# An adder convolution, a tanh attention and a spectral filter in one kernel: the maximum as the exponential's bias, joined products, and the score ahead of the adds

**Profile.** The page is one execution under the profiler, slowest core; times in us unless marked ns, Lnnn a source line. Parts: engine busy times, 40 slices in busy tenths (PEclk is TensorE's granted clock), DMA queues, the critical chain, the costliest instruction groups (busy, mean ns, idle before and its releaser), DMA issues.

```text
span 25195.3 us, 439070 instructions
## 1 busy us (share of the span) xinstructions
PE 21248.0 (84%) x168474; PEld 7358.0 (29%) x168474; DVE 21160.1 (84%) x18089; ACT 20756.4 (82%) x20079; POOL 19555.9 (78%) x17886
## 2 busy tenths in 40 slices
PE   7778888888888888888888888888888879999999
PEld 1212222222222222222222222222222224457777
DVE  9999999999999999999999999999999981111111
ACT  8879999999999999999999999999999899960000
POOL 8999999999999999999999999999999960000000
PEclk9999999999999999999999999999999999999999
DMA  0000000000000000000000000000000000011111
GB/s 10 1 2 2 2 4 2 4 2 4 2 4 2 2 4 2 4 1 4 2 4 2 4 2 4 2 4 2 4 2 3 2 19 19 23 30 44 44 43 42
DMA packets 239941, 225.16 MB, mean 9 GB/s; under 512 B 145454, under 2 KB 163630, under 8 KB 237774
## 3 DMA queue, kind: packets, MB, share of 16 engines
q1 hardware_dynamic: 237422, 195.96, 3.0%
q0 software_dynamic: 352, 0.07, 0.0%
HBM read 170.74 MB, written 16.86 MB: 7 GB/s over the span
## 4 chain that ended last, share of the span: by engine, by line
POOL 38%; DVE 29%; PE 18%; issue 12%; ACT 2%; POOLq 0%; DVEq 0%; DMA 0%; ACTq 0%; SPq 0%
POOL arena L583 38%; DVE arena L948 23%; PE xps L1251 9%; PE acc L1261 4%; DVE arena L875 4%; PE e_ps L1099 3%; PE acc L1086 2%; ACT arena L705 1%; DVE arena L861 1%; PE acc L1238 0%; DVE xps L920 0%; DVE arena L874 0%; POOLq L577 0%; PE xps L1207 0%; DVE arena L896 0%
## 5 line engine op out<-in xcount | busy, mean ns | idle before, releaser
L583 POOL TENSOR_SCALAR arena<-arena 128x1024 f32<-128x1024 f32 x17856 | 19541.6, 1125 | 1042.9 <-PE acc L1086 998.7
L948 DVE SCALAR_TENSOR_TENSOR arena<-xps,arena 128x992 f32<-128x992 f32 (+1 forms) x16000 | 18711.0, 1249 | 188.5 <-POOL arena L583 170.8
L705 ACT ACTIVATE arena<-arena 128x1024 f32 (+1 forms) x16384 | 17191.7, 1139 | 1677.3 <-PE e_ps L1099 1666.2
L1086 PE MATMUL acc<-arena 128*32 128x512 f32 x83456 | 10064.7, 609 | 3321.7 <-DVE arena L948 3310.1
L1099 PE MATMUL e_ps<-arena 128*32 128x512 f32 x65536 | 7910.7, 601 | 319.0 <-ACT arena L705 311.5
L1086 PEld LDWEIGHTS acc<-arena 128*32 128x32 f32 x83456 | 2418.0, 111 | 10551.8 <-DVE arena L948 6202.6
L1099 PEld LDWEIGHTS e_ps<-arena 128*32 128x32 f32 x65536 | 2036.2, 111 | 5352.6 <-issue 4216.4
L719 ACT ACTIVATE arena<-arena 128x1024 f32<-128x1024 f32 x3008 | 3258.6, 1142 | 238.1 <-PE acc L1086 238.0
L1018 DVE COPY arena<-xps 128x512 f32<-128x512 f32 x640 | 442.4, 691 | 3442.1 <-PE xps L1251 3441.8
L1251 PE MATMUL xps<-arena 128*128 128x512 f32 (+3 forms) x8192 | 2360.0, 438 | 19.7 <-issue 13.9
L781 ACT ACTIVATE arena<-xps 128x512 f32<-128x512 f32 x384 | 229.3, 597 | 2411.3 <-PE xps L1251 2411.3
(11 more groups left out here) (137 smaller groups left out, 1804.6 us busy)
## 6 DMA issues: line engine op xcount, KB each, us to landing
arena<-padded_filters SPq DMA_DIRECT2D x512, 256.5 KB, 3.1
arena<-in_x SPq DMA_DIRECT2D x32, 512.0 KB, 5.6
arena<-tokens_after_attention SPq DMA_DIRECT2D x17, 512.0 KB, 4.5
arena<-arena SPq DMA_DIRECT2D x16, 512.0 KB, 5.4
tokens_after_attention<-arena SPq DMA_DIRECT2D x16, 512.0 KB, 4.7
out<-arena SPq DMA_DIRECT2D x16, 512.0 KB, 4.2
arena<-in_L_ffn_M_phi_plus SPq DMA_DIRECT2D x16, 256.0 KB, 2.9
arena<-in_L_ffn_M_phi_minus SPq DMA_DIRECT2D x16, 256.0 KB, 3.4
```

The source lines that it names most:

```text
L583: last = v.tensor_scalar(slot_tile(un, s, q, grp).rearrange("p (h w) -> p h w", h=H), tap_of(src, p.base[q]), BIG, nw[:, c, p.base[q], o:o ...
L705: last = nc.scalar.activation(tring[:, (r % TRING) * GROUPS + j, :], kT[:, bass.ds(at, HW)], ACT.Tanh, bias=qT[:, bass.ds(at + (tile * P + ...
L948: last = v.scalar_tensor_tensor(here(t), there(xbuf(xk)), nw[:, c, tap, o:o + 1], here(t), ALU.max, ALU.add)
L1086: last = mm(acc[ROWS * grp:ROWS * (grp + 1), k * BANK:(k + 1) * BANK], hot, slot_tile(un, s, q, grp)[:, k * BANK:(k + 1) * BANK], start=Fa ...
```

**Starting point.**

- median of 3 runs: 25,200.63 us
- profiled execution / its span: 25,197.11 us / 25,195.3 us
- busy PE (TensorE) / DVE (VectorE): 21,248.0 / 21,160.1 us
- busy ACT (ScalarE) / POOL (GpSimd): 20,756.4 / 19,555.9 us
- GpSimd's last of 40 slices with work: 33rd
- chain that ended last: POOL 38%, DVE 29%, PE 18%, issue 12%

**Task.**

```python
# 1. adder convolution, twice (no multiplies), with batch norm, gate and residual
out[n,co,h,w] = -sum_k |patch(x) - w[co]|          # 128*9 terms
# 2. additive attention over the 1,024 positions, window of 3
h = tanh(q[:, :, None, :] + k[:, None, :, :] + bh)
e = einsum('bqkd,d->bqk', h, Wa[:, 0]) + ba[0]     # 1024 x 1024 scores
e = exp(e - max(e, axis=-1)); e = e * mask         # the maximum is over all, the mask keeps 3
a = e / (sum(e) + EPS);  out = einsum('bqk,bkd->bqd', a, inputs)
# 3. spectral filter: 16 causal filters, even and odd part, four lengths, each mixed by a matrix
out = sum over filters of (filter * u) @ M[k]
```

**Patch.** The subtraction of the maximum moves from VectorE's `score` to ScalarE, where it is the bias of the exponential, one activation for each of 8 tiles. `score` is called ahead of the slot's adds. In the last stage the even and odd positions of `acc` lie in one bank, so that a mixing product covers both; the 11 attention tiles there are spread over 6 images, not 4; the final add is in two halves.

```diff
-TAIL = 5
+TAIL = 7
-        SCORE = 5
+        SCORE = 4
     def stage(engine, image):
-            image(0, [(n - 2, 5), (n - 2, 6), (n - 2, 7)], None)
-            image(1, [(n - 1, 0), (n - 1, 1), (n - 1, 2)], n - 2)
-            image(2, [(n - 1, 3), (n - 1, 4), (n - 1, 5)], None)
-            image(3, [(n - 1, 6), (n - 1, 7)], None)
-            image(4, [], n - 1)
+            image(0, [(n - 2, 5), (n - 2, 6)], None)
+            image(1, [(n - 2, 7), (n - 1, 0)], None)
+            image(2, [(n - 1, 1), (n - 1, 2)], n - 2)
+            image(3, [(n - 1, 3), (n - 1, 4)], None)
+            image(4, [(n - 1, 5), (n - 1, 6)], None)
+            image(5, [(n - 1, 7)], None)
+            image(6, [], n - 1)
     # ScalarE, finish
-                nc.scalar.activation(expd[:, :, 0:3], of_image, ACT.Exp).then_inc(fin_act, 1)
+                at = parity(img)
+                for t in range(TILES):
+                    last = nc.scalar.activation(expd[:, t, 0:3], scores3[:, bass.ds(at * (TILES * 3) + 3 * t, 3)], ACT.Exp,
+                                                bias=minus_max[:, bass.ds(at * TILES + t, 1)])
+                last.then_inc(fin_act, 1)
     # VectorE, score
-                s.link(dve, v.tensor_scalar(m_cur, m_cur, col["ba"], None, ALU.subtract))
-                s.link(dve, v.tensor_reduce(e_cur, prod, AX.X, ALU.add))
-                s.link(dve, v.tensor_scalar(scores3[:, bass.ds(parity(img) * (TILES * 3) + 3 * k, 3)], e_cur, m_cur, None, ALU.subtract))
+                s.did(v.tensor_scalar(minus_max[:, bass.ds(parity(img) * TILES + k, 1)], m_cur, col["ba"], -1.0, ALU.subtract, ALU.mult))
+                s.did(v.tensor_reduce(scores3[:, bass.ds(parity(img) * (TILES * 3) + 3 * k, 3)], prod, AX.X, ALU.add))
     # VectorE, unit
+                    ended = ended_tile(s, att, hooks)
+                    if ended:
+                        score(*ended)
                     for k, q in enumerate(p.dve_quads):
                         ...
                         last.then_inc(dve_made, 1)
-                        ended = ended_tile(s, att, hooks)
-                        if k == 0 and ended:
-                            score(*ended)
     # TensorE, last stage
+            def positions(lo, hi):
+                k = lo // (HALF // 2)
+                return acc[:, k * BANK:(k + 1) * BANK].rearrange("p (a t) -> p a t", a=2)[:, :, lo - k * HALF // 2:hi - k * HALF // 2]
     # mix
-                    for par in range(2):
-                        for r, (lo, hi) in enumerate(SEGS):
-                            last = mm(acc[:, par * HALF + lo:par * HALF + hi], mf[:, k, odd, r, :], conv_out[:, n % 3, par, lo:hi],
-                                      start=False, stop=(n == NK - 1), skip_group_check=True)
+                    for r, (lo, hi) in enumerate(SEGS):
+                        last = mm(positions(lo, hi), mf[:, k, odd, r, :], conv_out[:, n % 3, :, lo:hi],
+                                  start=False, stop=(n == NK - 1), skip_group_check=True)
```

More of the change, by code:

```diff
@@ L173, in build @@
         colv = take(28)
-        scores3 = take(2 * TILES * 3)
+        scores3, minus_max = take(2 * TILES * 3), take(2 * TILES)
         expd = take(TILES, 4)
@@ L202, in build @@
         row = small[0:1, 8:40].rearrange("p (a b) -> p a b", b=4)
-        m_cur, e_cur = small[:, 40:41], small[:, 41:44]
+        m_cur = small[:, 40:41]
         s8, r8 = small[:, 44:52], small[:, 52:60]
@@ L646, in finish @@
                 act.sem_inc(act_turn, 1)
-                of_image = scores3[:, bass.ds(parity(img) * (TILES * 3), TILES * 3)].rearrange("p (t j) -> p t j", j=3)
-                nc.scalar.activation(expd[:, :, 0:3], of_image, ACT.Exp).then_inc(fin_act, 1)
+                at = parity(img)
[3 more added lines that the diff above has]
+                last.then_inc(fin_act, 1)
             def post(img, step):
@@ L1033, in image @@
                 dve.wait_ge(out_stored, (b + 1) * 16)
-                v.tensor_tensor(result.rearrange("p (t a) -> p t a", a=2), residual.rearrange("p (t a) -> p t a", a=2),
-                                acc[:, :].rearrange("p (a t) -> p t a", a=2), ALU.add).then_inc(result_ready, 1)
+                for k in range(BANKS):
+                    mine = slice(k * BANK, (k + 1) * BANK)
+                    last = v.tensor_tensor(result[:, mine].rearrange("p (t a) -> p t a", a=2), residual[:, mine].rearrange("p (t a) -> p t a", a=2),
+                                           acc[:, mine].rearrange("p (a t) -> p t a", a=2), ALU.add)
+                last.then_inc(result_ready, 1)
                 dve.wait_ge(result_ready, b + 1)
@@ L1237, in recent @@
                             for r, (lo, hi) in enumerate(SEGS):
-                                mm(acc[:, par * HALF + lo:par * HALF + hi], mu[:, tap, r, :], uT[:, src, 1 + lo - back:1 + hi - back],
-                                   start=(tap == 0 and r == 0), stop=False, skip_group_check=True)
+                                mm(positions(lo, hi)[:, par, :], mu[:, tap, r, :], uT[:, src, 1 + lo - back:1 + hi - back],
+                                   start=(par == 0 and tap == 0 and r < 2), stop=False, skip_group_check=True)
                 def filter_sums(n, par):
@@ L1271, in image @@
                     filter_sums(n, 1)
-                    if beside:
+                    if beside[1:]:
                         tanh_quad(*beside[1])
```

**After the run.** Faster: a run takes 2.6% less time than it did.

The kernel after takes 24,561.84 us (median of 3 runs, 24,561.35 to 24,563.59) against 25,200.63 us: a ratio of 0.9743, 95% interval 0.971 to 0.9775, so about 2.6% faster. The profiled execution's span is 24,560.0 us.

A forecast was written before the change was run, and what follows sets the result against it. GpSimd and VectorE together were taken to bound the convolution stage, TensorE the last stage. From 25,200 us, 420 came off for the convolutions and 290 for the last stage: 24,490 us, range 24,180 to 24,800.

The forecast's parts named there:

- its row, 963.5 us over 128 tiles: Last step of a score in the convolution stage: a VectorE subtraction on 3 elements per partition, 7.5 us each, to be deleted.
- the step from there to the end: Convolution stage: the 7.62 us between two adds hold up TensorE, which frees no ring buffers and stops GpSimd.
- some 930 us of VectorE time: VectorE time expected to go with the deleted subtraction, leaving a 1-element step and the 0.55 us reduction.
- up to 3.9 us a tile, about 450 us of VectorE time: Score ahead of the adds: VectorE waits for TensorE to take the last adder and tanh quads, over 115 tiles.
- 420 of them: Convolution gain counted from 480 us, with GpSimd's own work capping it at 1,043 us and ScalarE nearly full.
- 260 us for the joined products: Last stage, bound by TensorE: half the mixing instructions for the same columns, 0.5 us off each of 512 filters.
- 30 for the spreading of the tanh quads: Last stage: spreading the tanh quads was worth perhaps 30 us more.
- the 1.8 that I reckoned from the pace of the sums: Last stage: joined products of a filter take 1.8 us instead of 2.31, at the sums' 4.54 us for 2,560 columns.
- The way to be slower: New 1-element score step stalls like the old one, plus the 3.9 us wait: 25,360 us; slower had chance 0.03.

**Why the prediction was right, and where its terms were off.**

The prediction was 24,490 us with a range of 24,180 to 24,800, faster at 0.94; the kernel takes 24,561.84 us.

**The main cause.** Most of the time came from one VectorE instruction, a subtraction on 3 elements per partition at the end of each attention score. With that instruction alone rewritten as three 1-element ones, in the old kernel and the old place, the kernel went from 25,219.74 us, measured again beside it, to 24,701.16: 519 us. The prediction rested on its row, 963.5 us over 128 tiles, and on the step from there to the end: VectorE is held up, so TensorE frees no place in the ring of buffers that GpSimd fills for the convolutions, so GpSimd stops. The traces bear this out. Before, GpSimd stopped right behind the score, for more than 7 us at 79 of the 114 scores beside the convolutions; after, it made 432 instructions, three tiles, without a stop. The second part, 239 us, came from joining the mixing products of the last stage.

**What the instruction waited for.** The prediction gave no cause for its 7.5 us. The traces point to GpSimd. In the kernel before, by the timelines of VectorE and GpSimd:

```profile
12192.14 7.62 DVE L875 TENSOR_SCALAR arena<-arena 128x3 f32 x1 [0.15 <-DVE arena L874]
...
12354.01 10.90 DVE L875 TENSOR_SCALAR arena<-arena 128x3 f32 x1 [0.17 <-DVE arena L874]
```

```profile
12155.83 43.90 POOL L583 TENSOR_SCALAR arena<-arena 128x1024 f32<-128x1024 f32 x40 [5.69 <-PE acc L1086]
12208.54 157.44 POOL L583 TENSOR_SCALAR arena<-arena 128x1024 f32<-128x1024 f32 x144 [8.80 <-PE acc L1086]
```

The first subtraction ends at 12,199.76 us; GpSimd's row of 40 instructions without a pause between them ends at 12,199.73. The second ends at 12,364.91 us, one GpSimd instruction of 1.1 us ahead of the end of the row of 144 (12,365.98). Of the 114 subtractions beside the convolutions 27 end like the first, within 0.03 us behind the last instruction of such a row, and 83 like the second, behind the last but one. Only 4 end in the middle of a row, after 1.2 to 5.6 us. In the kernel after, the product of the attention weights waits like the first, by the same timelines:

```profile
12489.58 10.38 DVE L894 TENSOR_TENSOR arena<-arena 128x24 f32<-128x24 f32 x1
```

```profile
12464.93 35.00 POOL L585 TENSOR_SCALAR arena<-arena 128x1024 f32<-128x1024 f32 x32 [0.35 <-PE acc L1093]
```

They end at 12,499.96 and 12,499.93 us. In the last stage, where GpSimd has nothing to do, the same subtraction took 0.23 us in all 14 tiles:

```profile
L875 DVE TENSOR_SCALAR arena<-arena x14: 228/228/230, 20621.1 to 22531.4; 128x3 f32<-128x3 f32 x14
```

So these instructions mostly get through only when GpSimd's row of instructions runs out, and that comes about here because the ring fills while VectorE stands still. The Trainium skill, in "SBUF — State Buffer", section "Who interferes with whom", says that VectorE and GpSimd share a pair of SBUF ports, locked by whoever starts first, and that VectorE wants it for a `tensor_scalar` in a 2-port mode or for two SBUF inputs. The trace agrees on which instructions wait, although no row tells the mode: the 3-element subtraction and the product with two SBUF inputs waited, their forms on one element (0.21 us) or with an input in PSUM (0.18 us) did not. It differs on how long: the section has the loser wait until the other's instruction finishes, but 7.62 us are seven GpSimd instructions of 1.1 us, and 10.90 us are ten. It is not always so: in the kernel before, the maximum with zero behind the gate took 1.65 to 1.68 us in 12 of 15 images, with GpSimd's row going on behind it for five more instructions, and 8.2 to 13.3 us in the kernel after. What decides between the two is open.

**The wait was not all deleted.** I counted some 930 us of VectorE time as gone. Its busy time fell by 21,160.1 - 20,452.0 = 708 us. Two other instructions waited in its place: the maximum with zero behind the gate and the product of the attention weights went from 50.9 to 276.8 us, once GpSimd had no pause at scores any more. With one input of each moved to PSUM the kernel took 24,303.19 us, 259 us less than the kernel after. No step of the prediction had this.

**The score ahead of the adds.** I put a price on it of up to 3.9 us a tile, about 450 us of VectorE time. That was right as a wait: 3.76 us a tile, 431.3 us over the 114 tiles beside the convolutions, where none had been before. Its effect on the end is smaller: with the score back behind the four adds the kernel took 24,396.82 us, so the place costs 165 us. The step that was off is to count each us of that wait as a us of the end. VectorE has some slack: in a plain stretch a slot (the convolutions' unit of work, 8 of them to a tile) costs GpSimd 18 instructions, 157.44/144 x 18 = 19.7 us, and VectorE 16 adds of 112.09/96 = 1.17 us, 18.7 us, which leaves an estimated 1 us in a slot and 8 us in a tile. So GpSimd makes three plain tiles in a row without a stop although VectorE waits 3.76 us in each. It stops right behind the scores of the tiles that also hold an image's gate, normalization or finish (4.42 and 7.15 us at 11,982.55 and 12,627.84 us). Of its stops of over 2 us, 27 stand at a score, 156.7 us, and with the score put back 4, 10.2 us.

**The two errors offset.** I took 930 - 450 = 480 us and counted 420 of them, since ScalarE was nearly full; no run shows a part of ScalarE in it. Measured alone, removing the wait is worth 519 us and the place costs 165, which leaves 354; GpSimd's last instruction came 373 us earlier. The subtrahend was too large and so was the sum it was taken from, so that 420 came this near is in part luck.

**The last stage.** I took 260 us for the joined products and 30 for the spreading of the tanh quads. A filter's mixing went from 2.31 to 1.90 us, not to the 1.8 that I reckoned from the pace of the sums, so 0.41 x 512 = 210 us. With the products apart again the kernel took 24,801.0 us, 239 us more; their rows give 1,198.4 - 985.9 = 212.5 of it, and the rest is not assigned. The stage as a whole gave 262 us, which leaves some 20 for the spreading and the final add in halves.

**The way to be slower** needed the new 1-element step to stall because of its moving address. It took 0.21 us in all 128 tiles. The four pieces, -519 + 165 - 239 and some -20 for the spreading and the halves, come to -613 us, where -639 was measured, and -658 against the kernel before as it ran beside the experiments. The rest is not assigned; the 20 are themselves what was left over in the last stage.

**What to carry to other kernels.**

A tiny instruction whose mean is many times that of its neighbours may be waiting for something that no semaphore shows; lay the other engines' timelines beside it and look for what ends when it ends. Where VectorE works beside a busy GpSimd, give its small SBUF-to-SBUF steps an input in PSUM or a 1-element form, as here, and after removing one such wait look for the next instruction that meets it. Put a wait where its engine has slack: the score ahead of the adds cost 165 us although a plain tile could hold it, because other tiles could not.

**What the runs showed of the hardware that was not expected.**

- A VectorE subtraction on 3 elements, 0.23 us with GpSimd idle, took 8.4 us on average and up to 11.2 us beside a working GpSimd (114 of them); on 1 element it took 0.21 us in all 384.
- A 24-element product took 9.8 to 10.5 us beside GpSimd with both inputs in SBUF and 0.18 us with one of them in PSUM; a maximum over 128x1024 took 9.0 us on average from SBUF and 1.2 us from PSUM.
- The wait was not over with one GpSimd instruction of 1.1 us: in 110 of 114 subtractions it lasted to the end of the last or the last but one instruction of GpSimd's unbroken row.
